# LayerNorm statistics of a transformer layer on 8 cores: sums over the partitions by VectorE turns and small transfers instead of TensorE products of ones

### Which function is being tuned?

```python
q = (x @ Wq).reshape(B, S, H, Dh); v = (x @ Wv).reshape(B, S, H, Dh)   # B 4, S 2048, D 2048, H 16
states[0] = v[0]; states[t] = sigmoid(beta) * states[t-1] + v[t]       # scan over S, per head
y = (q * states).reshape(B, S, D)
y = (y - mean(y)) * rsqrt(var(y) + 1e-5) * ln_g + ln_b                 # LN1, over D
a = (y * silu(x @ Wg)) @ Wo
x = layernorm(x + a)                                                   # LN2
gate, up = split(x @ w_gate_up.T); x = layernorm(x + (silu(gate) * up) @ w_down.T)   # 8192 inner columns
```

### What was edited?

The products of ones are gone. VectorE turns `s1` and `s2` in blocks of 32 x 32 and sums each block's columns (`red`, 128 x 64); four transfers bring the four quarters of `red` side by side onto 32 partitions, VectorE adds them and makes mean, variance, 1/std (root on ScalarE) and -mean/std on 32 x 32 elements, and turns them back. One transfer writes the two rows of 1,024 to a DRAM scratch, and two read them back onto all 128 partitions, into `s2` and `s1` as before. In ScalarE's queue the root now stands behind the SiLU of panel 0, once for all tokens.

```diff
--- before.py
+++ after.py
@@ -95,6 +95,7 @@
     beta16 = dram("beta16", [1, H])
     lng_col = dram("lng_col", [128, KT])
     lnb_col = dram("lnb_col", [128, KT])
+    ln1_row = nc.dram_tensor("ln1_row", [2, TOK], F32).ap()
     out_loc = nc.dram_tensor("out_loc", [TOK, D], F32, kind="ExternalOutput").ap()
 
     es = contextlib.ExitStack()
@@ -136,8 +137,16 @@
     sil = small("sil", [128, 2 * NT], F32)
     warm = at("warm", [128, NT], BF16, nc.sbuf_base - 4 * KB)
     wr = at("wr", [128, 128], F32, nc.sbuf_base - 4 * KB)
+
+    sbase = nc.sbuf_base - 4 * KB
+    red = at("red", [128, 64], F32, sbase)
+    gat = at("gat", [32, 4 * 64], F32, sbase + 256)
+    tot = at("tot", [32, 64], F32, sbase + 1280)
+    lnm = at("lnm", [32, 64], F32, sbase + 1536)
+    lnv = at("lnv", [32, 64], F32, sbase + 1792)
+    lns = at("lns", [32, 64], F32, sbase + 2048)
+    lnt = at("lnt", [32, 64], F32, sbase + 2304)
     junk = at("junk", [128, 2 * NT], F32, nc.sbuf_base - 4 * KB)
-    ones = small("ones", [128, 128], F32)
     lng = small("lng", [128, KT], F32)
     lnb = small("lnb", [128, KT], F32)
     lam = small("lam", [128, H], F32)
...
@@ -218,6 +230,16 @@
         sy.dma_start(cfl[:, :], AP(cflag.tensor, 0, [[0, 128], [1, 1]])).then_inc(d_small, 16)
         sy.dma_start(lng[:, :], lng_col).then_inc(d_small, 16)
         sy.dma_start(lnb[:, :], lnb_col).then_inc(d_small, 16)
+
+        sy.wait_ge(s_red, 2)
+        for e in range(4):
+            sy.dma_start(gat[:, e * 64:(e + 1) * 64], red[32 * e:32 * e + 32, :]).then_inc(d_gat, 16)
+        sy.wait_ge(s_lnt, 1)
+        sy.dma_start(AP(ln1_row.tensor, 0, [[32, 32], [TOK, 2], [1, 32]]),
+                     AP(lnt, 0, [[64, 32], [32, 2], [1, 32]])).then_inc(d_lnw, 16)
+        sy.wait_ge(d_lnw, 16)
+        for t1, e in ((s2, 1), (s1, 0)):
+            sy.dma_start(t1[:, :], AP(ln1_row.tensor, e * TOK, [[0, 128], [1, TOK]])).then_inc(d_lnb, 16)
         for ci in (2, 3, 0, 1, 4, 5, 6, 7):
             if ci < 4:
                 sy.wait_ge(s_grp, {2: 60, 3: 64, 0: 68, 1: 72}[ci])
@@ -283,7 +305,6 @@
         g.wait_ge(s_fsc, 1)
         for m in range(2):
             g.memset(fs[:, m * 16 + 15:m * 16 + 16], EPS * D * D).then_inc(s_fsc, 1)
-        g.memset(ones[:, :], 1.0).then_inc(s_iota, 1)
         for i in range(4):
             panel(i)
         for c in range(4):
@@ -449,20 +470,6 @@
                 if dt == 0 and e == 1:
                     t.wait_ge(s_col, H + 1)
                 panel_group(i, g, 1 - e)
-            if dt in (1, 2):
-                f = dt - 1
-                if f == 0:
-                    t.wait_ge(s_iota, 2)
-                    t.wait_ge(s_pdve, sum_count(2, 2, 7))
-                    t.wait_ge(s_e, H)
-                    t.wait_ge(s_s1, H)
-                    t.wait_ge(s_s2, H - 1)
-                else:
-                    t.wait_ge(s_mu, 1)
-                    t.wait_ge(s_var, 1)
-                t.matmul(P[6][:, :], ones[:, :], s1[:, f * NT:(f + 1) * NT], start=True, stop=True)
-                t.matmul(P[7][:, :], ones[:, :], s2[:, f * NT:(f + 1) * NT],
-                         start=True, stop=True).then_inc(s_lst, 1)
 
 
         def wo_mm(ci, n, k):
@@ -486,8 +493,9 @@
                 if idx >= 8:
                     t.wait_ge(s_wev, idx - 7)
                 elif idx == 6:
-                    t.wait_ge(s_mu, 2)
-                    t.wait_ge(s_var, 2)
+                    t.wait_ge(s_e, H)
+                elif idx == 7:
+                    t.wait_ge(s_pdve, sum_count(2, 2, 7))
                 for k in range(KT):
                     mm = wo_mm(ci, n, k)
                 mm.then_inc(s_wo, 1)
@@ -640,13 +648,6 @@
                 sc.activation(gate[:, off:off + NT], P[bank_of(40 + gi)][:, :],
                               AF.Silu).then_inc(s_gsil, 1)
 
-        def mean_and_std(f):
-            sl = slice(f * NT, (f + 1) * NT)
-            sc.wait_ge(s_lst, f + 1)
-            sc.activation(s1[:, sl], P[6][:, :], AF.Copy, scale=1.0 / D).then_inc(s_mu, 1)
-            sc.wait_ge(s_var, f + 1)
-            sc.activation(s2[:, sl], s2[:, sl], AF.Sqrt, bias=epsc[:, 0:1]).then_inc(s_std, 1)
-
         def affine(k):
             sc.wait_ge(s_a, k + 1)
             if k >= 2:
@@ -657,11 +658,10 @@
 
         sc.wait_ge(s_iota, 1)
         silu(0)
-        silu(1)
-        mean_and_std(0)
-        silu(2)
-        mean_and_std(1)
-        silu(3)
+        sc.wait_ge(s_var, 1)
+        sc.activation(lnv[:, 32:64], lnv[:, 0:32], AF.Sqrt, bias=epsc[0:32, 0:1]).then_inc(s_std, 1)
+        for dt in (1, 2, 3):
+            silu(dt)
         for dt in range(4, KT):
             for k in ([2 * dt - 8, 2 * dt - 7] if dt < 8 else [dt]):
                 affine(k)
@@ -799,19 +799,31 @@
         v.wait_ge(s_s2, H - 2)
         v.tensor_add(s2[:, :], s2[:, :], sq[:, :]).then_inc(s_s2, 1)
 
-        for f in range(2):
-            sl = slice(f * NT, (f + 1) * NT)
-            v.wait_ge(s_mu, f + 1)
-            v.tensor_mul(st[:, sl], s1[:, sl], s1[:, sl]).then_inc(s_msq, 1)
-            v.wait_ge(s_msq, f + 1)
-            v.scalar_tensor_tensor(s2[:, sl], P[7][:, :], 1.0 / D, st[:, sl],
-                                   ALU.mult, ALU.subtract).then_inc(s_var, 1)
-            v.wait_ge(s_std, f + 1)
-            v.reciprocal(s2[:, sl], s2[:, sl]).then_inc(s_rstd, 1)
-            v.wait_ge(s_rstd, f + 1)
-            v.scalar_tensor_tensor(s1[:, sl], s1[:, sl], -1.0, s2[:, sl],
-                                   ALU.mult, ALU.mult).then_inc(s_ln1, 1)
-        v.wait_ge(s_ln1, 2)
+        v.wait_ge(s_s1, H)
+        v.transpose(atmp[:, 0:TOK], s1[:, :]).then_inc(s_trn, 1)
+        v.wait_ge(s_s2, H - 1)
+        v.transpose(atmp[:, TOK:2 * TOK], s2[:, :]).then_inc(s_trn, 1)
+        for e in range(2):
+            v.wait_ge(s_trn, e + 1)
+            v.tensor_reduce(red[:, e * 32:(e + 1) * 32], AP(atmp, e * TOK, [[2 * TOK, 128], [32, 32], [1, 32]]),
+                            AX.X, ALU.add).then_inc(s_red, 1)
+        v.wait_ge(d_gat, 64)
+        v.tensor_reduce(tot[:, :], AP(gat, 0, [[256, 32], [1, 64], [64, 4]]), AX.X, ALU.add).then_inc(s_tot, 1)
+        v.wait_ge(s_tot, 1)
+        v.tensor_scalar_mul(lnm[:, :], tot[:, :], 1.0 / D).then_inc(s_mean, 1)
+
+        v.wait_ge(s_mean, 1)
+        v.tensor_mul(tot[:, 0:32], lnm[:, 0:32], lnm[:, 0:32]).then_inc(s_msq, 1)
+        v.wait_ge(s_msq, 1)
+        v.tensor_sub(lnv[:, 0:32], lnm[:, 32:64], tot[:, 0:32]).then_inc(s_var, 1)
+        v.wait_ge(s_std, 1)
+        v.reciprocal(lns[:, 32:64], lnv[:, 32:64]).then_inc(s_rstd, 1)
+        v.wait_ge(s_rstd, 1)
+        v.scalar_tensor_tensor(lns[:, 0:32], lnm[:, 0:32], -1.0, lns[:, 32:64],
+                               ALU.mult, ALU.mult).then_inc(s_ln1, 1)
+        v.wait_ge(s_ln1, 1)
+        v.transpose(lnt[:, :], lns[:, :]).then_inc(s_lnt, 1)
+        v.wait_ge(d_lnb, 32)
 
         def normalise(k):
             if k >= 2:
```

More of the change, by code:

```diff
@@ L177, in build_program @@
     d_car, d_wo = sem("d_car"), sem("d_wo")
+    d_gat, d_lnw, d_lnb = sem("d_gat"), sem("d_lnw"), sem("d_lnb")
     d_xr = [sem(f"d_xr{i}") for i in range(NCH)]
@@ L182, in build_program @@
     d_out = sem("d_out")
-    s_st, s_grp, s_z, s_lst, s_wo = sem("s_st"), sem("s_grp"), sem("s_z"), sem("s_lst"), sem("s_wo")
+    s_st, s_grp, s_z, s_wo = sem("s_st"), sem("s_grp"), sem("s_z"), sem("s_wo")
     s_gate, s_up, s_dn = sem("s_gate"), sem("s_up"), sem("s_dn")
@@ L190, in build_program @@
     s_lam, s_ll, s_wexp, s_qev, s_col = sem("s_lam"), sem("s_ll"), sem("s_wexp"), sem("s_qev"), sem("s_col")
-    s_sq, s_mu, s_std, s_aff, s_gsil = sem("s_sq"), sem("s_mu"), sem("s_std"), sem("s_aff"), sem("s_gsil")
+    s_sq, s_std, s_aff, s_gsil = sem("s_sq"), sem("s_std"), sem("s_aff"), sem("s_gsil")
     s_std2, s_xb, s_fsil = sem("s_std2"), sem("s_xb"), sem("s_fsil")
@@ L197, in build_program @@
     s_y, s_s1, s_s2, s_msq, s_var = sem("s_y"), sem("s_s1"), sem("s_s2"), sem("s_msq"), sem("s_var")
+    s_trn, s_red, s_tot, s_mean = sem("s_trn"), sem("s_red"), sem("s_tot"), sem("s_mean")
     s_rstd, s_ln1, s_ar, s_a, s_y2 = sem("s_rstd"), sem("s_ln1"), sem("s_ar"), sem("s_a"), sem("s_y2")
+    s_lnt = sem("s_lnt")
     s_wev, s_bn, s_mv, s_rs2, s_nm2 = sem("s_wev"), sem("s_bn"), sem("s_mv"), sem("s_rs2"), sem("s_nm2")
```

### Where does the old version spend its time?

One profiled execution on the slowest core, in us unless ns is written; L12 is line 12 of the kernel. 1 busy time (PEld: TensorE's weight loads), 2 busy tenths in 40 slices (PEclk: granted clock), 3 DMA queues, 4 the chain that ended last, 5 costly groups with the idle time before them and its releaser, 6 DMA issues.

```text
span 1794.7 us, 21164 instructions; the slowest of 8 cores (1792.8 to 1794.7 us)
## 1 busy us (share of the span) xinstructions
PE 1781.9 (99%) x8350; PEld 808.5 (45%) x8350; DVE 544.0 (30%) x798; ACT 212.8 (12%) x345; POOL 99.2 (6%) x196
## 2 busy tenths in 40 slices
PE   8999999999999999999999999999999999999998
PEld 3444444444444444444444444444444444444443
DVE  5318868355210122111122111122111122111136
ACT  2011134211200000000000000000000000000025
POOL 3111110000000000000000000000000000000000
PEclk9999999999999999999999999999999999999999
DMA  9998666291167445554445444445554445446304
GB/s 169 168 171 141 110 106 117 83 211 36 24 113 121 71 77 84 81 84 75 71 76 85 74 71 71 70 77 82 83 84 75 71 76 84 75 70 101 65 24 165
DMA packets 49280, 165.76 MB, mean 92 GB/s; under 512 B 20768, under 2 KB 21024, under 8 KB 35872
## 3 DMA queue, kind: packets, MB, share of 16 engines
q0 software_dynamic: 26784, 141.83, 47.6%
q1 hardware_dynamic: 20960, 18.64, 3.7%
q10 hardware_dynamic: 1440, 3.93, 0.6%
HBM read 293.63 MB, written 8.39 MB: 168 GB/s over the span
## 4 chain that ended last, share of the span: by engine, by line
PE 99%; DMA 1%; DVE 0%; ACT 0%; issue 0%; SPq 0%; DVEq 0%; ACTq 0%
PE p L518 25%; PE p L509 25%; PE p L525 22%; PE p L386 14%; PE p L469 6%; PE p L346 5%; PE p L570 3%; DMA x_f<-x_t 1%; PE p L427 0%; PE p L464 0%; PE p L463 0%; ACT acc L713 0%; DVE xT L727 0%; DVE xsq L905 0%; DVE acc L901 0%
## 5 line engine op out<-in xcount | busy, mean ns | idle before, releaser
L518 PE MATMUL p<-act,gu 128*128 128x512 bf16 x2048 | 463.0, 379 | 0.0
L509 PE MATMUL p<-act,gu 128*128 128x512 bf16 x2048 | 463.0, 379 | 0.0
L525 PE MATMUL p<-wd_s,hbuf 128*128 128x512 bf16 x1792 | 396.0, 379 | 0.0
L882 DVE TENSOR_TENSOR hbuf<-sil,p 128x512 bf16<-128x512 f32 x128 | 88.0, 688 | 789.5 <-PE p L518 789.0
L509 PEld LDWEIGHTS p<-act,gu 128*128 128x128 bf16 x2048 | 200.2, 98 | 241.8
L518 PEld LDWEIGHTS p<-act,gu 128*128 128x128 bf16 x2048 | 200.2, 98 | 241.9
L525 PEld LDWEIGHTS p<-wd_s,hbuf 128*128 128x128 bf16 x1792 | 175.2, 98 | 211.6
L386 PE MATMUL p<-xT,ring 128*128 128x512 bf16 x1152 | 252.4, 379 | 0.0
L868 DVE TENSOR_TENSOR acc<-acc,p 128x512 f32<-128x512 f32 x224 | 154.1, 688 | 233.4 <-PE p L525 233.4
L686 ACT ACTIVATE sil<-p 128x512 f32<-128x512 f32 x128 | 76.4, 597 | 1178.3 <-PE p L509 1178.3
L386 PEld LDWEIGHTS p<-xT,ring 128*128 128x128 bf16 x1152 | 112.5, 98 | 132.8 <-issue 1.1
(11 more groups left out here) (93 smaller groups left out, 497.8 us busy)
## 6 DMA issues: line engine op xcount, KB each, us to landing
gu<-wgu POOLq DMA_DIRECT2D x64, 1024.0 KB, 10.2
wd_s<-wd POOLq DMA_DIRECT2D x31, 1024.0 KB, 16.1
ring<-wpan POOLq DMA_DIRECT2D x36, 512.0 KB, 7.2
wo_s<-wo POOLq DMA_DIRECT2D x16, 512.0 KB, 9.3
acc<-x_loc SPq DMA_DIRECT2D x8, 1024.0 KB, 12.2
xcar<-x_car POOLq DMA_DIRECT2D x8, 512.0 KB, 22.7
out_loc<-acc ACTq DMA_DIRECT2D x8, 416.0 KB, 3.7
xT<-x_t POOLq DMA_DIRECT2D x6, 512.0 KB, 30.1
```

The costliest lines, as they stand in the source:

```text
L509: mm = t.matmul(gb[:, :], gu[:, off + k * 128:off + (k + 1) * 128], AP(act, n2 * 4 * D + k * 128, [[NCH * D, 128], [D, 4], [1, 128]]), sta ...
L518: mm = t.matmul(ub[:, :], gu[:, off + D + k * 128:off + D + (k + 1) * 128], AP(act, n2 * 4 * D + k * 128, [[NCH * D, 128], [D, 4], [1, 128]]),
L525: return t.matmul(P[4 + q % 4][:, :], hbuf[:, hoff:hoff + 128], rhs, start=(kk == 0), stop=(kk == WP - 1))
L882: v.tensor_mul(hbuf[:, off:off + NT], sil[:, (u % 2) * NT:(u % 2 + 1) * NT], P[2 + u % 2][:, :]).then_inc(s_fh, 1)
```

### How fast was the old version?

| | us |
|---|---|
| median of the runs | 1796.92 |
| profiled execution, its time / its span on the slowest core | 1796.27 / 1794.7 |
| TensorE matmul busy | 1781.9 (99%) |
| VectorE / ScalarE / GpSimd busy | 544.0 / 212.8 / 99.2 |
| share of the chain that ended last: PE / DMA / all others | 99% / 1% / 0% |
| products of the gate, v and q panels (one line) | 252.4, 14% of the chain |
| granted TensorE clock, mean of the core | 0.998 |

### What was expected?

TensorE was taken to set the pace, so removing the products gave 1796.92 - 3.43 = 1793.5 us, with the statistics' longer road costing nothing if the rows landed by about 277 us; range 1792.4 to 1797.0 us.

### What happened to the run time?

About level: a run takes 0.14% more time than it did.

The kernel after takes 1799.7 us (median), against 1797.11 us for the kernel before in the same rounds: ratio 1.0014, 95% interval 1.0008 to 1.002. It is slower by a little, where 1793.5 us had been forecast. The medians are over all executions; in 4 of the 23 of the kernel after, a die ran at a lower clock, and the ratios leave such executions out: in the other 19 the slowest core took 1795.9 to 1799.7 us and the fastest 1789.2 to 1791.0. The profiled execution took 1799.25 us, its slowest core 1797.4 us.

What follows compares the result with a forecast made beforehand.

Steps and rivals of the forecast that it cites:

- The products of ones hold TensorE 3.43 us.: Four float32 products in TensorE's queue, two pairs at 1.71 + 1.72 us; taking them out wins 3.43 us.
- The small gather: Transfers bringing the sums' quarters together, after about 250.5 us; bounded by 3.7 us, the landing time of a 416 KB store.
- the small write: Transfer of the two rows to DRAM, before the read-back; bounded by 3.7 us, the landing time of a 416 KB store.
- TensorE notices only if the rows land after about 277 us.: At gate group 14, needing group 8's SiLU behind two affine passes: rows may land until about 277 us at no cost.
- The rows are back by 273.9 us.: End of the statistics' road: 250.5 + 3.7 + 3.8 + 3.7 + 12.2 = 273.9 us, against 269.67 before.
- the small passes: Tiny VectorE passes in the statistics' road, with the root and its table load: about 3.8 us.
- The bound of 12.2 us for the read-back: Reading the rows back onto all partitions, 1 MB: at most 12.2 us, the landing time of a 1 MB load.
- The way to the other side: the small transfers queue behind the weight loads.: Rows land near 285 us, TensorE stalls about 8 us, kernel takes about 1801.5 us; chance of slower 0.10.

### Why was the prediction wrong?

The main cause: TensorE did gain the 3.4 us of the four products of ones, but the new transfers of 8 KB were issued among weight loads of 512 KB and, on the slowest core, landed in 7.6 us (gather) and 7.7 us (write) instead of the 1.7 and 1.4 measured with the loads held back; TensorE then waited 1.95 and 2.61 us for banks of the gate that ScalarE had not emptied. With the same instructions and the weight loads held until the rows were back, the kernel took 0.9981 of the time before (0.9972 to 0.9991) in place of 1.0014, and no core waited for such a bank.

- *The products of ones hold TensorE 3.43 us.* Right, as far as the runs resolve it. Leaving out the whole road of the statistics, with the products already gone, gave 1793.8 us against 1797.47, 3.7 us less; with the loads held it was 1794.18, 3.3 us less. The intervals of the two ratios reach from 1.6 to 5.2 us less.
- *The small gather (the quarters of the sums brought onto 32 partitions) and the small write (of the rows to DRAM) each take at most 3.7 us, the landing time of a 416 KB store.* This is the step that failed. That store ran at the end of the kernel, from 1744 us on, where the trace has no weight load. The gather took 8.2 to 11.0 us by VectorE's wait for it, over eight cores, and the write 7.0 to 7.7 us on the four cores where it came behind loads and 1.4 to 1.7 us on the others. Size was the wrong measure, and company the right one. The DMA issues of the kernel before list four transfers of 0.5 to 8 KB among the first loads of x and weights, with 7.9 to 17.7 us to landing, here the first and the last of them:

  ```profile
  lam<-beta SPq DMA_DIRECT2D x1, 8.0 KB, 7.9
  ...
  lnb<-lnb_col SPq DMA_DIRECT2D x1, 8.0 KB, 17.7
  ```

  They stood behind two loads of 512 KB of SyncE's own as well, so they are no exact price, but they were the nearer rows. The page "DMA: Bandwidth & Descriptors" of the Trainium skill says, in the section "Issuing engines are not separate DMA queues", that transfers started by different engines run on the same 16 DMA engines and interleave; the trace agrees in so far as SyncE's 8 KB took 7.7 us behind GpSimd's loads and 1.4 us without them. Its section "Queues, rings and completion order" has each DMA engine take turns between queues packet by packet. What the packets did in between, and so why 8 KB waited this long, no run here shows.
- *TensorE notices only if the rows land after about 277 us.* Half right. The deadline held: in the run with the root moved two panels later, TensorE got its bank 6.98 us after the rows on every core that waited (about 7 had been put), which puts the latest time for the rows between 275.8 and 278.8 us, by core; with rows at 274.94 us there was no wait, at 280.45 us one of 3.9 us. But an earlier deadline was left out: the root's new place in the queue was put at nothing, without a reason. The root now stands in ScalarE's queue ahead of the SiLU of panel 1, whose bank TensorE wants again at about 264 us, and so the gather had a deadline of its own. The sums came at 261.16 us on the slowest core, the root was done at 264.29, that SiLU began at 265.60, and TensorE stood 1.95 us. Moving the root behind the SiLU of panel 2 took that stall away and left the time at 1.0014 of before, since the late rows then cost 4.5 us in one piece.
- *The rows are back by 273.9 us.* They came at 282.85 us on the slowest core, at 281.60 on another and at 274.12 to 278.68 us on six. The slowest core's sum was 250.53 us for the start of the gather, 10.63 for the gather, 4.62 for the small passes and the root, 7.76 for the write and 9.31 for the read-back, where 250.5, 3.7, 3.8, 3.7 and 12.2 had been put. So the small passes were 0.8 us short as well. The bound of 12.2 us for the read-back was a fair one: 5.9 to 12.3 us over the eight cores, 6.3 on the slowest core with the weight loads held. Only with the loads held just until the write was issued did it take 17.4 us, at no cost.
- *The way to the other side: the small transfers queue behind the weight loads.* This is what happened, at less than the price put on it (8 us of stall, 1801.5 us); it was given a chance of 1 in 10. The sum was also made for one core, from one core's trace. Whose write falls behind the loads differs from core to core and from run to run: in the profiled execution three cores ended at 1789.5 to 1790.9 us with no wait, core 1 at 1797.4 with 4.8 us for the gate's SiLU and another 1.2 for a load of the carry's x. In every execution that the ratio counts the slowest core took 1795.9 us or more, against at most 1792.6 with the loads held, so some core lost time each time.

What stays open: why 8 KB waits so long behind the loads, and the 1.2 us that the slowest core also lost at the carry's load in the profiled execution. That wait lies at about 115 us, ahead of the statistics, stands on one core of the kernel before (0.5 us) and of two of the later runs too (1.0 and 0.4 us), and was not examined; the change is not its cause as far as these rows go.

### What carries over to other kernels?

A small transfer on the path between two engines is to be priced by what the DMA engines carry in that stretch, from a small transfer in the same company, and not by its size. Where prefetched loads have slack, holding them for the few microseconds of such a chain can be free: here the first held load went out some 16 us late (at 266.71 us, where the kernel after issues it 0.6 us behind the start of the gather), and no core waited for a panel. And an operation that waits for a chain of transfers should not stand in an in-order queue ahead of one that frees TensorE's banks, or its deadline belongs into the sum; on eight cores the sum is that of the unluckiest core.

### What did the runs show of the hardware?

- The write of 8 KB landed in 1.4 to 2.1 us where no weight load had been issued in the 5 us before it, and in 6.0 to 8.9 us where it was issued up to 1.5 us behind two loads of 512 KB; a lead of 0.5 us over the loads (write issued at 258.44 us, load at 258.97) was enough for 1.4 us.
- Four float32 products of 128 x 512, at 1.71 us a pair, take 3.43 us in the timeline; the runs in which nothing took their place on the path were 3.3 and 3.7 us faster, with intervals from 1.6 to 5.2 us.
